# A two-layer LSTM and feed-forward kernel: recurrent weights in two fp16 parts instead of three bf16 parts

## Chip, cores and metric

One NeuronCore of a Trainium2 chip runs the whole program. The metric is the device time of one execution in microseconds (us); the median of three executions of the kernel before is 355.48 us.

## What is computed

The input x is 16 sequences of 128 steps of 128 numbers. Two blocks follow each other, each an LSTM and then a feed-forward part, with a residual sum around each:

```python
def step(carry, xw_t):                 # both LSTMs; h0 = cond_1024, c0 = 0
    prev_h, prev_c = carry
    preact = xw_t + prev_h @ Wh        # xw = x @ Wx + b; [16, 512]
    i, f, o, g = jnp.split(preact, 4, axis=1)
    next_c = sigmoid(f) * prev_c + sigmoid(i) * tanh(g)
    next_h = sigmoid(o) * jnp.tanh(next_c)
    return ((next_h, next_c), next_h)
x = x + L0_ffn(L0_lstm(x, cond))       # routing over 64 tiles, spline table, layer norm
x = x + L1_ffn(L1_lstm(x, cond))       # 64 units with 16 inner relus each
```

The recurrence is the point: step t of a layer needs h of step t-1, and 128 steps follow each other in each layer. The second layer needs the first block's result of the same step.

## The kernel before

**Chunks and rounds.** The 128 steps are cut into 16 chunks of 8 steps (128 tokens). The program is a list of 20 rounds, unrolled. In round r, layer 0 does chunk r, the first feed-forward part works on chunk r-1, layer 1 does chunk r-2 with a lag of two steps, and the second feed-forward part is on chunks r-3 and r-4. A round has 16 halves: an even half is one step of layer 0, an odd half one step of layer 1. In rounds 0 and 1 layer 0 is alone, in rounds 16 to 18 layer 1 is alone, and between them both run.

**Order.** There is no scheduler. Every engine walks the same halves and puts its share of the step first and then what tables such as `ROUTE_AT`, `RELU_AT` or `L1_X_AT` place into that half (`fill`). Engines execute in order, so an instruction that waits holds up all that stand behind it on its engine. Semaphores tie the engines together.

**One step of a layer.** TensorE adds the recurrent product to a PSUM bank that already holds bias and x @ Wx (`h_part`). ScalarE takes one tanh over the four gates of the step (`gate_tanh`; the sigmoids are tanhs of half the argument). VectorE mixes (`lstm_mix`, `lstm_cell`), ScalarE takes the tanh of the cell (`cell_tanh_`), VectorE writes h rounded to fp16, `h_high` (`lstm_h`), and again in fp32, `h_now` (`lstm_h_now`). GpSimd subtracts the two and gives the rest in fp16, `h_low` (`low_part`). So h is carried as two fp16 parts, scaled by 2^14 times 2.

**The recurrent product.** The weights `wh` are split into three bf16 parts, `whb`. With `h_high`, all three parts are multiplied for each of four gates, with `h_low` the first two: 12 and 8 pairs of a weight load and a 16-column matmul. The `h_high` pairs are issued as soon as `h_high` is there, the `h_low` pairs wait for GpSimd:

```python
for part in range(2):
    if part == 1:
        between()
    pe.wait_ge(part_ready[l][part], c.count(STEPS, s))
    for q, g in enumerate(GATE):
        for wp in range(3 - part):
            mm = pe.matmul(pre[l][p][:, q, s], whb[l][:, wp, g * D:(g + 1) * D], ...)
```

The first step of each layer takes h0 in three bf16 parts and 24 pairs.

**Around it.** `x_part` adds x @ Wx of one gate for the next chunk as an fp32 matmul of 128 columns (four per chunk and layer, two instructions each), on the banks that `set_bias` (ScalarE) has filled with the bias. `x_t` and `x1_t` are the transposed inputs, copied out of PSUM by ScalarE. The weights of layer 0 are split by VectorE before the first step; those of layer 1 in round 0 by ScalarE (`prepare_lstm1`, halves 3, 5, 7 and 9) and GpSimd (its `fill`, halves 7 and 11). VectorE's `set_up(n)` spreads the preparation of the feed-forward parts over the odd halves of rounds 0 and 1.

**Names.** Of the lines that the profile shows, L500 is the pair of the recurrent product (L491 in a layer's first step), L476 `x_part`, L394 `h_low`, L704 the gate tanh, L708 the cell's tanh, L940 and L947 the mixing, L953 `h_high`, L958 `h_now`, L669 and L699 the bias writes, L404 GpSimd's first subtraction for layer 1's weights, L421 the power that gives the layer norm's 1/sqrt (`rstd`), L413 and L621 the one-hot row and its transposition, L600 and L640 transpositions of tokens.

## Time and profile before

| what | value |
|---|---|
| median of 3 executions | 355.48 us (355.35 to 355.5) |
| the profiled execution's own time | 355.54 us |
| its span, first to last instruction | 353.7 us |
| granted TensorE clock, mean of the span | 1.000 of full |
| TensorE matmul / weight load busy | 83% / 72% |
| VectorE busy | 80% |
| ScalarE busy | 56% |
| GpSimd busy | 26% |
| chain that ended last: VectorE / TensorE / ScalarE / GpSimd | 44% / 26% / 14% / 6% |

How to read it: the profiled execution took 355.54 us, of which 353.7 us lie between its first and last instruction. Busy shares are averages over stretches with different limits. Matmuls are pipelined, and the ends that the profile gives them are modelled: a record of a matmul is about 0.18 us long, while the next starts some 0.03 us after it, so a busy TensorE is not one that could do no more. The chain follows the work back from the last instruction to what released it, and tells which engine's time counted.

### The profile page before, as it was taken

Reading aid. Unit: us, or ns where it says so; the run is one execution under the profiler, and the core shown is the slowest. Engines: PE = TensorE matmul, PEld = TensorE weight load, DVE = VectorE, ACT = ScalarE, POOL = GpSimd, SP = SyncE. Lnnn points to the kernel's source line nnn. Section 1 sums busy time; section 2 is a strip of 40 time slices with the busy share of each in tenths; the row PEclk is TensorE's granted clock in tenths of the full one; section 3 lists DMA queues with packets and bytes.
Section 4 is the critical chain, followed back from the end, with each engine's and each line's share of the span. In section 5 each row is a group of like instructions: output and inputs, shape, how many; then the busy total and the mean of one; then the engine's idle time right before and its main releaser. Section 6 shows DMA issues by size and latency. Waiting matters only on the chain.

```text
span 353.7 us, 14939 instructions
## 1 busy us (share of the span) xinstructions
PE 294.2 (83%) x5727; PEld 253.7 (72%) x5727; DVE 284.6 (80%) x1834; ACT 197.6 (56%) x859; POOL 92.5 (26%) x369
## 2 busy tenths in 40 slices
PE   5356789999999999999999999999999998766541
PEld 4344577879797878787878878797979786644430
DVE  3478677789888988898898989898988898876353
ACT  3423344566666666565656565666666665644444
POOL 2040214142323223322323231324132323221110
DMA  3310000000000000000000000000000000000000
GB/s 88 88 21 3 9 3 10 2 12 2 4 19 3 17 6 17 2 20 2 19 4 18 2 19 2 18 5 8 12 4 19 9 5 9 2 10 1 9 3 15
DMA packets 8256, 4.58 MB, mean 13 GB/s; under 512 B 2975, under 2 KB 7672, under 8 KB 8184
## 3 DMA queue, kind: packets, MB, share of 16 engines
q1 hardware_dynamic: 8024, 3.36, 3.7%
q8 instruction: 45, 0.74, 0.9%
q10 hardware_dynamic: 160, 0.27, 0.2%
q14 instruction: 27, 0.22, 0.2%
HBM read 2.57 MB, written 1.05 MB: 10 GB/s over the span
## 4 chain that ended last, share of the span: by engine, by line
DVE 44%; PE 26%; ACT 14%; POOL 6%; issue 6%; SPq 2%; DMA 1%; ACTq 0%; DVEq 0%
PE pre L500 17%; DVE mixed L940 8%; DVE gates L947 7%; PE pre L476 5%; ACT cell_tanh L708 5%; DVE h_high L953 5%; ACT gates L704 4%; DVE inner L1046 3%; ACT relus L716 3%; POOL rstd L421 3%; POOL one_hot L413 3%; DVE h_now L958 2%; DVE seg L984 2%; DVE gate_v L992 2%; DVE seg L988 2%
## 5 line engine op out<-in xcount | busy, mean ns | idle before, releaser
L500 PEld LDWEIGHTS pre<-h_high,whb 128*128 128x128 bf16 x3048 | 113.6, 107 | 66.8 <-DVE h_high L953 60.6
L500 PE MATMUL pre<-h_high,whb 128*128 128x16 f16 x3048 | 126.8, 177 | 31.6 <-DVE h_high L953 29.3
L394 POOL TENSOR_TENSOR h_low<-h_now,h_high 128x16 f16<-128x16 f32 x256 | 56.7, 221 | 238.7 <-DVE h_now L958 238.7
L708 ACT ACTIVATE cell_tanh<-gates 128x16 f32<-128x16 f32 x256 | 55.0, 215 | 91.7 <-DVE gates L947 87.8
L500 PE MATMUL pre<-h_low,whb 128*128 128x16 f16 x2032 | 95.6, 176 | 2.9 <-POOL h_low L394 2.9
L476 PE MATMUL pre<-x_t,wx 128*128 128x128 f32 x256 | 95.6, 485 | 1.0 <-ACT wx L674 0.6
L704 ACT ACTIVATE gates<-pre 128x64 f32<-128x64 f32 x256 | 55.1, 215 | 45.5 <-PE pre L500 38.5
L500 PEld LDWEIGHTS pre<-h_low,whb 128*128 128x128 bf16 x2032 | 74.9, 105 | 4.6 <-POOL h_low L394 4.3
L940 DVE SCALAR_TENSOR_TENSOR mixed<-gates 128x48 f32<-128x48 f32 x256 | 53.4, 209 | 26.3 <-ACT gates L704 20.3
L476 PEld LDWEIGHTS pre<-x_t,wx 128*128 128x128 f32 x256 | 63.7, 313 | 1.4 <-issue 0.7
L953 DVE TENSOR_TENSOR h_high<-mixed,cell_tanh 128x16 f16<-128x16 f32 x256 | 46.3, 181 | 19.4 <-ACT cell_tanh L708 14.0
L716 ACT ACTIVATE relus<-s,kb,kw 128x128 f32<-128x128 f32 x128 | 60.8, 482 | 0.0
L947 DVE SCALAR_TENSOR_TENSOR gates<-mixed 128x16 f32<-128x16 f32 x256 | 47.6, 186 | 5.8
L958 DVE TENSOR_TENSOR h_now<-mixed,cell_tanh 128x16 f32<-128x16 f32 x256 | 43.1, 168 | 0.0
L1046 DVE SCALAR_TENSOR_TENSOR inner<-relus,kw,inner 128x128 f32<-128x128 f32 x112 | 39.0, 348 | 1.0
L699 ACT ACTIVATE pre<-bias_q 128x256 f32<-128x256 f32 x62 | 22.7, 368 | 0.0
L590 PE MATMUL ps_d<-wout,inner 128*128 128x128 f32 x32 | 12.1, 483 | 4.5 <-DVE inner L1046 4.5
L621 PE MATMUL ps_b<-identb,one_hot 128*128 128x128 bf16 x16 | 4.2, 265 | 9.1 <-POOL one_hot L413 9.1
L590 PEld LDWEIGHTS ps_d<-wout,inner 128*128 128x128 f32 x32 | 8.1, 313 | 4.8 <-DVE inner L1046 4.8
L421 POOL TENSOR_TENSOR rstd<-var_eps,minus_half 128x1 f32<-128x1 f32 x16 | 9.5, 595 | 7.3 <-DVE var_eps L1078 7.3
L413 POOL TENSOR_TENSOR one_hot<-in_cluster,in_local 128x64 bf16<-128x64 f32 x32 | 8.7, 293 | 5.4 <-DVE in_local L1007 5.2
L621 PEld LDWEIGHTS ps_b<-identb,one_hot 128*128 128x128 bf16 x16 | 1.7, 104 | 10.3 <-issue 10.3
(165 smaller groups left out, 315.1 us busy)
## 6 DMA issues: line engine op xcount, KB each, us to landing
x_tok<-in_x SPq DMA_DIRECT2D x16, 64.0 KB
out_x<-o_tok SPq DMA_DIRECT2D x16, 64.0 KB
wh<-in_L_cond_Wh SPq DMA_DIRECT2D x2, 256.0 KB, 3.2
wx<-in_L_cond_Wx ACTq DMA_DIRECT2D x1, 256.0 KB, 3.9
wx<-in_L_cond_Wx SPq DMA_DIRECT2D x1, 256.0 KB, 4.1
beta<-in_L_ffn_norm_beta SPq DMA_DIRECT2D x1, 64.0 KB, 3.0
gamma<-in_L_ffn_norm_gamma SPq DMA_DIRECT2D x1, 64.0 KB, 3.7
table<-in_L_ffn_directions SPq DMA_DIRECT2D x2, 32.0 KB, 2.3
```

Of the source, the lines that this page charges most:

```text
L394: nc.gpsimd.tensor_tensor(h_low[l][p][:, now], h_now[l][:, :], h_high[l][p][:, now], ALU.subtract).then_inc(part_ready[l][1], 1)
L476: pe.matmul(bank, wx[l][:, g * D:(g + 1) * D], src[:, :], start=False, stop=False, skip_group_check=True)
L500: mm = pe.matmul(pre[l][p][:, q, s], whb[l][:, wp, g * D:(g + 1) * D], h_part_of(l, was, part, before), start=False, stop=True, skip_group ...
L699: nc.scalar.activation(pre[l][p][:, at].rearrange("d q s b -> d q (s b)"), bias_q[:, l, at].unsqueeze(2).to_broadcast([D, 2, TOK]), ACT.Id ...
L704: nc.scalar.activation(gates[l][:, IFO:IFO + 4], pre[l][c.parity][:, :, s], ACT.Tanh).then_inc(gates_ready[l], 1)
L708: nc.scalar.activation(cell_tanh[l][:, :], gates[l][:, CELL], ACT.Tanh, scale=0.5).then_inc(tanh_ready[l], 1)
L716: nc.scalar.activation(relus[:, j, :], s1[:, :], ACT.Relu, bias=kb1[:, j:j + 1], scale=kw1[:, j:j + 1]).then_inc(relus_ready, 1)
L940: nc.vector.scalar_tensor_tensor(out=mixed[l][:, :], in0=gates[l][:, IFO:IFO + 3], scalar=1.0, in1=gates[l][:, OPEN:CELL + 1:4], op0=ALU.a ...
L947: nc.vector.scalar_tensor_tensor(out=gates[l][:, CELL], in0=mixed[l][:, 2], scalar=0.5, in1=mixed[l][:, 1], op0=ALU.mult, op1=ALU.add).the ...
L953: nc.vector.tensor_tensor(h_high[l][c.parity][:, s * B:(s + 1) * B], mixed[l][:, 0], cell_tanh[l][:, :], ALU.mult).then_inc(part_ready[l][ ...
L958: nc.vector.tensor_tensor(h_now[l][:, :], mixed[l][:, 0], cell_tanh[l][:, :], ALU.mult).then_inc(h_ready[l], 1)
L1046: nc.vector.scalar_tensor_tensor(out=inner[:, :], in0=relus[:, j, :], scalar=kw2[:, j:j + 1], in1=inner[:, :], op0=ALU.mult, op1=ALU.add). ...
```

## The change

Each layer's recurrent weights are multiplied by a power of two, found on the chip from the largest absolute weight, and are then split into two fp16 parts. Everything that is added in the same PSUM bank (the bias, and x @ Wx by way of `x_t` and `x1_t`) is multiplied by the same power, `pre_scale`, and the gate tanh takes the inverse, `gate_scale`, as its scale. Both are tiles of one number per partition, where the gate tanh had no scale operand before. A step now has 8 pairs with `h_high` and 8 with `h_low`. The first step of a layer multiplies fp32 weights with fp32 h0, four matmuls.

The power for a layer is found so: VectorE takes the largest of each row, TensorE spreads the 128 row results over all partitions (`spread_max`), VectorE takes their largest, and a chain of operations on one number per partition leaves the scales. For layer 0 this stands ahead of the first step, for layer 1 in round 0. The diff, cut to its core:

```diff
-        whb = [sb(f"whb{l}", [D, 3, 4 * D], BF16) for l in range(2)]
+        whb = [sb(f"whb{l}", [D, 2, 4 * D], F16) for l in range(2)]
...
@@ GpSimd, fill
-                if r.first and (half, after) in ((7, 1), (11, 1)):
-
-                    pool.wait_ge(l1_scaled, 4 if half == 7 else 5)
-                    if half == 7:
-                        nc.gpsimd.tensor_tensor(wh[1][:, :], wh[1][:, :], whb[1][:, 0], ALU.subtract).then_inc(l1_rest, 1)
-                    else:
-                        nc.gpsimd.tensor_tensor(whb[1][:, 2], wh[1][:, :], whb[1][:, 1], ALU.subtract).then_inc(l1_w_ready, 1)
+                if r.first and (half, after) == (11, 1):
+
+                    pool.wait_ge(wh_high[1], 1)
+                    nc.gpsimd.tensor_tensor(whb[1][:, 1], wh[1][:, :], whb[1][:, 0], ALU.subtract).then_inc(wh_low[1], 1)
@@ TensorE, h_part
-                    pe.wait_ge(start_ready, 3)
-                    for part in range(3):
-                        for q, g in enumerate(GATE):
-                            for wp in range(3 - part):
-                                mm = pe.matmul(pre[l][p][:, q, s], whb[l][:, wp, g * D:(g + 1) * D], h0_parts[part],
-                                               start=False, stop=True, skip_group_check=True)
+                    pe.wait_ge(start_ready, 1)
+                    pe.wait_ge(wh_scaled[l], 2)
+                    for q, g in enumerate(GATE):
+                        mm = pe.matmul(pre[l][p][:, q, s], wh[l][:, g * D:(g + 1) * D], h0[:, :],
+                                       start=False, stop=True, skip_group_check=True)
...
-                            for wp in range(3 - part):
+                            for wp in range(2):
...
+            def spread_max(l):
+
+                pe.wait_ge(row_max_ready[l], 1)
+                pe.matmul(max_ps[l], row_max[l][:, :].to_broadcast([D, D]), ident[:, :], start=True, stop=True).then_inc(max_ps_ready[l], 1)
+
+            spread_max(0)
             pe.wait_ge(wx0_ready, 1)
             pe.wait_ge(xt_ready, 1)
             pe.wait_ge(bias_set[0], 1)
             for q in range(4):
                 x_part(0, 0, x_t[0], q)
-            pe.wait_ge(lstm0_w_ready, 1)
@@ TensorE, fill
+                if half == 5 and r.first:
+                    spread_max(1)
@@ ScalarE
-            act.wait_ge(bias_ready, 3)
+            act.wait_ge(w_lstm0_x, 16)
+            nc.scalar.activation(wx[0][:, 0:3 * D], wx[0][:, 0:3 * D], ACT.Identity, scale=0.5).then_inc(wx0_ready, 1)
             act.wait_ge(bank_open, 1)
+            act.wait_ge(bias_ready, 4)
...
-            nc.scalar.activation(x_t[0][:, :], turn_ps, ACT.Identity).then_inc(xt_ready, 1)
+            nc.scalar.activation(x_t[0][:, :], turn_ps, ACT.Identity, scale=pre_scale[0][:, :]).then_inc(xt_ready, 1)
...
                 if half == 7:
-                    nc.scalar.activation(wx[1][:, 0:3 * D], wx[1][:, 0:3 * D], ACT.Identity, scale=0.5).then_inc(l1_w_ready, 1)
+                    act.wait_ge(scale_ready[1], 1)
+                    nc.scalar.activation(wh[1][:, 0:3 * D], wh[1][:, 0:3 * D], ACT.Identity, scale=scale_ifo[1][:, :]).then_inc(wh_scaled[1], 1)
+                    nc.scalar.activation(wh[1][:, 3 * D:], wh[1][:, 3 * D:], ACT.Identity, scale=scale_g[1][:, :]).then_inc(wh_scaled[1], 1)
...
                 act.wait_ge(pre_ready[l], c.count(STEPS, s + 1))
-                nc.scalar.activation(gates[l][:, IFO:IFO + 4], pre[l][c.parity][:, :, s], ACT.Tanh).then_inc(gates_ready[l], 1)
+                nc.scalar.activation(gates[l][:, IFO:IFO + 4], pre[l][c.parity][:, :, s], ACT.Tanh,
+                                     scale=gate_scale[l][:, :]).then_inc(gates_ready[l], 1)
@@ VectorE
+            def find_scale(l, w_loaded, loads):
+
+                dve.wait_ge(w_loaded, loads)
+                nc.vector.tensor_reduce(row_max[l][:, :], wh[l][:, :], AX_X, ALU.max, apply_absolute_value=True).then_inc(row_max_ready[l], 1)
+
+            def set_scale(l):
+
+                dve.wait_ge(max_ps_ready[l], 1)
+                nc.vector.tensor_reduce(w_max[l][:, :], max_ps[l], AX_X, ALU.max).then_inc(scale_step[l], 1)
...
+                nc.vector.tensor_scalar(gate_scale[l][:, :], w_pow[l][:, :], 1.0 / W_SCALE, None, ALU.mult).then_inc(scale_step[l], 1)
+                dve.wait_ge(scale_step[l], 4)
+                nc.vector.reciprocal(pre_scale[l][:, :], gate_scale[l][:, :]).then_inc(scale_step[l], 1)
...
+                nc.vector.tensor_scalar(scale_g[l][:, :], pre_scale[l][:, :], 0.5 / H_SCALE, None, ALU.mult).then_inc(scale_ready[l], 1)
+                nc.vector.tensor_scalar(bias_q[:, l], bias_q[:, l], pre_scale[l][:, :], None, ALU.mult).then_inc(bias_ready, 1)
+
+            find_scale(0, w_lstm0, 16)
...
+            set_scale(0)
...
+                if n == 2:
+                    find_scale(1, w_lstm1, 32)
+                if n == 3:
+                    set_scale(1)
```

Two places show what the rows of an engine become. The first is TensorE in round 0, from step 2 of layer 0 to step 3. In it `part0_ready0` is the semaphore of layer 0's `h_high`, and L612 is the transposition of the next chunk's tokens (L600 before).

```order
19 L505 MATMUL pre_0<-h_high_0,whb 128x16 [waits part0_ready0]
20 L505 MATMUL pre_0<-h_high_0,whb 128x16 x7
21 L505 MATMUL pre_0<-h_low_0,whb 128x16 [waits part1_ready0]
22 L505 MATMUL pre_0<-h_low_0,whb 128x16 x7
23 L513 MATMUL ps_a<-ident,row_max 128x128 [waits row_max_ready1]
24 L612 MATMUL ps_b<-ident,x_tok 128x128 [waits xt_ready,x_loaded1]
25 L505 MATMUL pre_0<-h_high_0,whb 128x16 [waits part0_ready0]
```

A matmul with a wait of its own, row 23, now stands between the `h_low` pairs of one step and the `h_high` pairs of the next; before, only the transposition stood there, behind 12 and 8 pairs.

The second place is ScalarE in the same round, from the gate tanh of step 3 to that of step 4.

```order
18 L712 ACTIVATE gates<-pre_0,gate_scale 128x64 [waits pre_ready0]
19 L717 ACTIVATE cell_tanh<-gates 128x16 [waits cell_ready0]
20 L693 ACTIVATE wh<-wh,scale_ifo 128x384 [waits scale_ready1]
21 L694 ACTIVATE wh<-wh,scale_g 128x128
22 L712 ACTIVATE gates<-pre_0,gate_scale 128x64 [waits pre_ready0]
```

Rows 20 and 21, which wait for layer 1's scales, took the place of one row that waited for nothing (L690, the halving of `wx`).

## Rows read from the trace of the kernel before

**Rows 1.** The page: busy time and share of each engine.

```profile
PE 294.2 (83%) x5727; PEld 253.7 (72%) x5727; DVE 284.6 (80%) x1834; ACT 197.6 (56%) x859; POOL 92.5 (26%) x369
```

**Rows 2.** Chain of waits, shares by line: 11 to 50, 50 to 307, 307 to 344 us.

```profile
by line: PE pre L500 18.9%; DMA gamma<-in_L_ffn_norm_gamma 9.6%; DVE mixed L940 8.1%; issue 7.7%; ACT cell_tanh L708 6.9%; DVE h_high L953 5.8%; DVE gates L947 5.7%; ACT gates L704 5.7%; DVE csum L897 5.0%; PE pre L476 2.0%; DVE ranks L1002
...
by line: PE pre L500 15.9%; DVE mixed L940 9.1%; DVE gates L947 7.4%; PE pre L476 6.5%; issue 5.2%; ACT cell_tanh L708 4.9%; DVE h_high L953 4.5%; ACT gates L704 3.9%; DVE inner L1046 3.4%; POOL rstd L421 3.3%; POOL one_hot L413 3.0%; DVE h
...
by line: PE pre L500 30.4%; ACT gates L704 9.3%; issue 8.0%; DVE mixed L940 7.4%; DVE inner L1046 7.3%; DVE h_high L953 7.0%; DVE gates L947 4.9%; ACT cell_tanh L708 4.8%; ACT relus L716 4.2%; POOL rstd L421 1.6%; POOL one_hot L413 1.5%; DV
```

**Rows 3.** Timeline, layer 0 alone: start, length, instructions, [idle before <- releaser].

```profile
15.54 0.17 DVE L953 TENSOR_TENSOR h_high<-mixed,cell_tanh 128x16 f16<-128x16 f32 x1 [0.28 <-ACT cell_tanh L708]
...
15.77 0.49 PE L500 MATMUL pre<-h_high,whb 128*128 128x16 f16 x12 [0.96 <-DVE h_high L953]
15.88 0.21 POOL L394 TENSOR_TENSOR h_low<-h_now,h_high 128x16 f16<-128x16 f32 x1 [1.81 <-DVE h_now L958]
...
16.15 0.38 PE L500 MATMUL pre<-h_low,whb 128*128 128x16 f16 x8
```

**Rows 4.** Timeline of TensorE, both layers running, a group that came late.

```profile
191.63 0.51 PE L500 MATMUL pre<-h_high,whb 128*128 128x16 f16 x12
192.00 0.36 PE L500 MATMUL pre<-h_low,whb 128*128 128x16 f16 x8
```

**Rows 5.** Groups of ScalarE by form: count, busy us, mean ns of one, idle before.

```profile
L704 ACT ACTIVATE gates<-pre 128x64 f32<-128x64 f32 x256 | 55.1, 215 | 45.5 <-PE pre L500 38.5 <-PE pre L491 2.4
...
L736 ACT ACTIVATE tanhs<-ps_a,half_inv_temp 128x72 f32<-128x72 f32 x16 | 5.0, 314 | 0.1
...
L743 ACT ACTIVATE x_t<-ps_b 128x128 f32<-128x128 f32 x15 | 4.0, 266 | 0.0
L754 ACT ACTIVATE spline<-ps_c 128x65 f32<-128x65 f32 x16 | 3.6, 226 | 1.0 <-PE ps_c L533 0.5
```

**Rows 6.** Chain of waits in order of time, one round: start, length, what.

```profile
185.56 0.53 PE pre L500 x20
```

**Rows 7.** Timeline of the start, to layer 0's second step.

```profile
4.61 0.60 ACT L669 ACTIVATE pre<-bias_q 128x512 f32<-128x512 f32 x1 [1.12 <-PE pre L461]
...
5.98 0.18 PEld L470 LDWEIGHTS ps_c<-ident,cond 16*128 16x128 f32 x1 [0.22 <-DMA cond<-in_cond]
...
6.00 0.69 DVE L817 TENSOR_TENSOR whb<-wh,whb 128x512 bf16<-128x512 f32 x1
...
6.83 2.07 PE L476 MATMUL pre<-x_t,wx 128*128 128x128 f32 x8 [0.56 <-ACT wx L674]
...
8.48 0.63 PEld L491 LDWEIGHTS pre<-h,whb 128*128 128x128 bf16 x12
...
9.57 0.22 ACT L704 ACTIVATE gates<-pre 128x64 f32<-128x64 f32 x1 [2.40 <-PE pre L491]
...
11.51 0.37 PE L576 MATMUL ps_d<-ident,raw 64*128 64x64 f32 x1 [1.98 <-DMA gamma<-in_L_ffn_norm_gamma]
...
11.81 0.49 PE L500 MATMUL pre<-h_high,whb 128*128 128x16 f16 x12
```

**Rows 8.** Timeline of round 0, where layer 1's weights are prepared.

```profile
14.36 0.45 PE L600 MATMUL ps_b<-ident,x_tok 128*128 128x128 f32 x1
...
15.57 0.51 ACT L680 ACTIVATE wh<-wh 128x384 f32<-128x384 f32 x1
...
16.25 0.16 DVE L872 RECIPROCAL half_inv_temp<-temp 128x1 f32<-128x1 f32 x1
...
16.45 0.15 DVE L874 TENSOR_SCALAR half_inv_temp<-half_inv_temp 128x1 f32<-128x1 f32 x1
...
16.83 0.21 DVE L940 SCALAR_TENSOR_TENSOR mixed<-gates 128x48 f32<-128x48 f32 x1 [0.22 <-ACT gates L704]
...
18.04 1.20 POOL L404 TENSOR_TENSOR wh<-wh,whb 128x512 f32<-128x512 f32 x1
...
18.81 0.49 DVE L940 SCALAR_TENSOR_TENSOR mixed<-gates 128x48 f32<-128x48 f32 x1 [0.58 <-ACT gates L704]
```

More of the change, by code:

```diff
@@ L12 @@
 F16 = mybir.dt.float16
+I32 = mybir.dt.int32
 AX_X = mybir.AxisListType.X
@@ L26 @@
 H_SCALE = 2.0 ** 14
+W_SCALE = 2.0 * H_SCALE * 2.0 ** 13
 OPEN, IFO, CELL = 3, 4, 11
@@ L262, in build @@
         set_dve = sem("set_dve")
-        wx0_ready, lstm0_w_ready = sem("wx0_ready"), sem("lstm0_w_ready")
-        l1_scaled, l1_rest, l1_w_ready = sem("l1_scaled"), sem("l1_rest"), sem("l1_w_ready")
+        wx0_ready = sem("wx0_ready")
+        row_max_ready, max_ps_ready = [sem(f"row_max_ready{l}") for l in range(2)], [sem(f"max_ps_ready{l}") for l in range(2)]
+        scale_step, scale_ready = [sem(f"scale_step{l}") for l in range(2)], [sem(f"scale_ready{l}") for l in range(2)]
+        wh_scaled, wh_high, wh_low = [sem(f"wh_scaled{l}") for l in range(2)], [sem(f"wh_high{l}") for l in range(2)], \
+            [sem(f"wh_low{l}") for l in range(2)]
+        wx1_ready = sem("wx1_ready")
         identb_ready = sem("identb_ready")
@@ L496, in h_part @@
                             between()
+                        if c.first and s == 1 and part == 0:
+                            pe.wait_ge(wh_high[l], 1)
+                            pe.wait_ge(wh_low[l], 1)
                         pe.wait_ge(part_ready[l][part], c.count(STEPS, s))
                         for q, g in enumerate(GATE):
-                            for wp in range(3 - part):
+                            for wp in range(2):
                                 mm = pe.matmul(pre[l][p][:, q, s], whb[l][:, wp, g * D:(g + 1) * D],
@@ L691, in prepare_lstm1 @@
                 if half == 9:
-                    act.wait_ge(l1_rest, 1)
-                    nc.scalar.activation(whb[1][:, 1], wh[1][:, :], ACT.Identity).then_inc(l1_scaled, 1)
+                    act.wait_ge(wh_scaled[1], 2)
+                    nc.scalar.activation(whb[1][:, 0], wh[1][:, :], ACT.Identity).then_inc(wh_high[1], 1)
+                if half == 11:
+                    nc.scalar.activation(wx[1][:, 0:3 * D], wx[1][:, 0:3 * D], ACT.Identity, scale=0.5).then_inc(wx1_ready, 1)
             def set_bias(l, p, pair):
@@ L742, in fill @@
                     act.wait_ge(xt_ps_ready, r.count(1, 2))
-                    nc.scalar.activation(x_t[1 - p][:, :], turn_ps, ACT.Identity).then_inc(xt_ready, 1)
+                    nc.scalar.activation(x_t[1 - p][:, :], turn_ps, ACT.Identity, scale=pre_scale[0][:, :]).then_inc(xt_ready, 1)
                 if here == H_TOK_AT and c0.real:
@@ L756, in fill @@
                     act.wait_ge(x1t_ps_ready, c0.count(1, 1))
-                    nc.scalar.activation(x1_t[:, :], turn_ps, ACT.Identity).then_inc(x1t_ready, 1)
+                    nc.scalar.activation(x1_t[:, :], turn_ps, ACT.Identity, scale=pre_scale[1][:, :]).then_inc(x1t_ready, 1)
                 if here == S1_AT and c1.real:
@@ L804, in _ @@
             nc.vector.tensor_copy(bias_q[:, :, 3:4], turned_bias[:, :, 3:4]).then_inc(bias_ready, 1)
-            dve.wait_ge(w_lstm0, 16)
-            nc.vector.tensor_scalar(whb[0][:, 0, ifo], wh[0][:, ifo], 0.25 / H_SCALE, None, ALU.mult).then_inc(set_dve, 1)
-            count[0] += 1
-            first_part = done(nc.vector.tensor_scalar(whb[0][:, 0, g_], wh[0][:, g_], 0.5 / H_SCALE, None, ALU.mult))
-            dve.wait_ge(set_dve, first_part)
-            done(nc.vector.scalar_tensor_tensor(out=wh[0][:, ifo], in0=wh[0][:, ifo], scalar=0.25 / H_SCALE, in1=whb[0][:, 0, ifo],
-                                                op0=ALU.mult, op1=ALU.subtract))
@@ new lines, in _ @@
+            set_scale(0)
+            dve.wait_ge(scale_step[0], 6)
+            dve.wait_ge(scale_ready[0], 1)
+            nc.vector.tensor_scalar(wh[0][:, ifo], wh[0][:, ifo], scale_ifo[0][:, :], None, ALU.mult).then_inc(wh_scaled[0], 1)
+            nc.vector.tensor_scalar(wh[0][:, g_], wh[0][:, g_], scale_g[0][:, :], None, ALU.mult).then_inc(wh_scaled[0], 1)
+            dve.wait_ge(wh_scaled[0], 2)
+            nc.vector.tensor_copy(whb[0][:, 0], wh[0][:, :]).then_inc(wh_high[0], 1)
+            dve.wait_ge(wh_high[0], 1)
```

45 lines of the change are left out of this document (20 added, 25 removed).

## The prediction, made before the changed kernel ran

> **What bounds the kernel now.** I read the engines' busy shares first, then the chain of waits by stretch, then single steps in the timeline. By busy time TensorE and VectorE are near each other, 83% and 80% [rows 1], so neither share says what four fewer pairs a step are worth. The chain does: between 50 and 307 us, where both layers run, its largest line is the recurrent product with 15.9%, the rest being spread over VectorE, ScalarE and GpSimd; where layer 1 is alone the recurrent product has 30.4% [rows 2]. That looks like a case for fewer pairs. The timeline of one step says what the share is made of. `h_high` ends at 15.54 + 0.17 = 15.71, the 12 pairs start at 15.77, `h_low` ends on GpSimd at 15.88 + 0.21 = 16.09, and the eight pairs with `h_low` start at 16.15 [rows 3]. They start 0.06 us after GpSimd is done. The same 0.06 lies between `h_high` and its pairs, so it is the time of a semaphore, and **the low part waits for GpSimd, not for the 12 pairs**. Where both layers run, some groups come late because TensorE had other work: there 12 pairs take 192.00 - 191.63 = 0.37 us, 0.031 each [rows 4], with `h_low` long there.
>
> **The steady pairs.** Four pairs fewer are 4 x 0.031 = 0.12 us, but only for a group that started late. In a step on time, the low part could start at 15.77 + 8 x 0.031 = 16.02 and still has to wait for 16.15: gain 0. I looked through a round from 175.8 to 194.5 (18.7 us): of 16 groups, 9 start within 0.08 of their `h_high` and gain nothing; 7 start 0.12 to 0.49 late and free TensorE 0.06 to 0.12 earlier. Most of these are followed by a gate tanh that waits for ScalarE (a bias write) or by a mixing that waits for VectorE, and lose it again. Two carry it to the next step: the one behind the one-hot transposition, 20 pairs in 0.53 us on the chain [rows 6], which gives back 0.10, and the one at 191.63 [rows 4], which gives back 0.13. That is 0.23 a round.
>
> The Trainium skill has a larger price ("TensorE: Matmul & The Clock Gate", LDWEIGHTS): a weight load takes its columns divided by 1.2 ns, 107 ns for 128 columns, so four pairs would be 0.43 us, and the two places of a round would return 0.86. By that, the sum below would be 8.6 us lower. The trace disagrees for these loads: 12 of them fit into 0.37 us [rows 4].
>
> **The gate tanh.** It gets a scale operand from memory, 256 times. The row of before that has one is `tanhs`: 314 ns with 72 columns. Without one, 65 columns take 226 and the gate tanh, 64 columns, 215 [rows 5]. Seven columns more are worth little (128 columns take 266, 63 columns for 40 ns, so 5 ns). I take 0.09 us for the operand; the bounds are 0 (if it were fetched while the engine waits) and 0.099 (314 - 215). It lies right between TensorE and the mixing, on every step's loop. The Trainium skill gives the same price, 93 ns for each pointer operand ("ScalarE: Activation LUTs", What ACT_TABLE_LOAD costs), and the rows agree.
>
> Where one layer is alone, nothing covers it. From 11 to 50 us the gate tanhs have 5.7% of 39 us, 2.2 us or 10 of about 0.22; from 307 to 344, 9.3% of 37, 3.4 us or 15 [rows 2]. That is 10 x 0.09 = 0.9 and 15 x 0.09 = 1.35, less 0.1 in each for a late group: **+0.8 and +1.25**. Where both run, they have 3.9% of 257 us, 10 us; a piece there is 0.12 to 0.23 long, so some 55 in 13.7 rounds, four a round. Following the delay through the round, I find five that count (halves 5, 7, 9, 11 and 13; in the others the mixing comes later anyway, because VectorE has routing work, or the delay ends in ScalarE's slack): 5 x 0.09 - 0.01 (slack in half 5) - 0.23 = **+0.21 a round, 13.7 rounds: +2.9**.
>
> **The start of layer 0.** Before, `x_part` starts at 6.83 [rows 7]. Now it waits for bias and `x_t` in the new scale. `spread_max(0)` stands behind the transposition of cond, whose load starts at 5.98 [rows 7], so it ends at about 6.63 (0.45 for an fp32 matmul of 128 columns [rows 8]). The row maximum, 512 columns on VectorE, is done before: the nearest row takes 0.69 [rows 7]. Then VectorE's chain: the maximum of 128 (0.26), five dependent operations on one number at 16.45 - 16.25 = 0.20 each [rows 8], one more started 0.17 later, and the bias in 0.23, done at 8.1. ScalarE writes the bias (0.60 [rows 7], the next starts 0.1 before its end) and copies `x_t` (0.27 + 0.09 [rows 5]): `x_part` starts at 9.0, 2.2 later. Its end moves from 8.48 [rows 7] to 10.67. The first step then is four fp32 matmuls, eight instructions. Price from both sides: at most what `x_part` takes for as many, 8.48 - 6.83 = 1.65; at least eight loads of 0.18, the record of an fp32 load [rows 7], 1.44. I take 1.45, since 16 columns stream through in little time. The gate tanh starts at 10.67 + 1.45 + 0.2 = 12.3 instead of 9.57. But step 1 did not start when step 0 was done: its pairs wait until 11.81 behind the transposition of `raw`, whose data came at 11.51 [rows 7]. Now `h_high` comes at 13.5 and the pairs start at 13.6: **+1.8**. The split of the weights into fp16 ends near 9.8, under this.
>
> **Layer 1's scale in round 0.** Two waits are new, as the order of the change shows. (1) VectorE takes the row maximum after `h_now` of step 2, from 15.72 for about 0.68; TensorE's `spread_max(1)` waits for it ahead of the pairs of step 3, which started at 15.77 [rows 3]. With that matmul and the transposition that now runs behind it (0.45 a record [rows 8], some 0.15 of it beside the next one, so 0.3 each), the pairs start at 17.0, and do so late, so they save the 0.12 and GpSimd's wait. The mixing moves from 16.83 [rows 8] to 17.9, of which 0.09 is the operand, already counted: **+1.0**. With the bounds of a pass of 512 columns, 0.43 to 0.69, this is 0.8 to 1.0. (2) ScalarE waits at half 7 for `scale_ready`, 1.3 us of VectorE's chain as above after `h_now` of step 3 (its end stands 1.10 before the mixing at 18.81 [rows 8]), and then scales 384 and 128 columns, 0.51 + 0.09 [rows 8] and 0.30 + 0.09, before the gate tanh of step 4. That ends at 20.14, and the mixing comes at 20.16 instead of 18.81: 1.35 less the counted 0.09. GpSimd's first subtraction of 1.20 us is gone, beside which that mixing took 0.49 instead of 0.21: back 0.28. **+1.0**.
>
> **Small.** Layer 1's first step, in round 2, has 1.45 of fp32 in place of 24 pairs (0.7), but ScalarE's bias writes hold its gate tanh back anyway: **+0.1**. Of GpSimd's two subtractions for layer 1's weights one stays where it was, in half 11. `x_t` and `x1_t` are 0.09 longer and wait nowhere for it in a full round.
>
> **The sum.** 0.8 + 1.25 + 2.9 + 1.8 + 1.0 + 1.0 + 0.1 = 8.9 us (8.85). The profiled execution took 355.54, the median is 355.48, so the sum applies to either: **364.4 us**, 2.5% slower. Its own range: the start 1.3 to 2.6, the two waits 1.4 to 2.6, a round 0.0 to 0.45 (0 to 6.2 us), the rest 1.7 to 2.4: 360 to 368.5, as not all end on one side.
>
> **Rivals.**
> *TensorE's queue decides* (the faster side). If the low part followed the pairs rather than GpSimd, every group on the chain would lose a fifth. The recurrent product has 15.9% of 257, 18.9% of 39 and 30.4% of 37 us, 59.5 us in all; a fifth is 11.9. The overheads of start and round 0, 3.8, stay, and the tanh would hide in ScalarE's idle time: 355.5 - 11.9 + 3.8 = 347.4. It decides once a group starts more than about 0.18 behind its `h_high`. For it: 7 of 16 groups do start late. Against it: [rows 3]. 7%.
> *The operand is hidden.* Then the 0.09 falls away everywhere, the 0.23 a round stays (3.2), and start and round 0 cost 3.7 with layer 1's step: 355.5 + 3.7 - 3.2 = 356.0. For it: `tanhs` has no wait in front, so its row can't show the case of an engine that waits. Against: nothing shows a fetch ahead. 7%.
> *Every operand counts.* If the delays don't fall into slack, each layer pays 8 x 0.09 = 0.72 a round without any return: 13.7 x 0.72 = 9.9 in place of 2.9, 371.4. Against: VectorE was late for half of the mixings. 5%.
> My forecast keeps 81%.
>
> **How the numbers follow.** Predicted 364.4. The range reaches to 357 below, toward the hidden operand, and to 368.5 above; left out are the first two rivals, the third and the tails, some 2 in 10. What a measurement of this kernel can tell from no change is about 0.2%, 0.7 us. Faster by more: 7% and a part of the second rival, 0.09. Within: 0.04. Slower: 0.87.
>
> **What would show it.** Right: the gate tanh's mean at 305 to 310 ns; in a step of one layer alone, the low part still 0.06 behind `h_low`, with TensorE idle between 8 and 8 pairs, and a period 0.09 us longer than before; a full round of 18.9 us; step 1's pairs near 13.6; two new waits in round 0, of TensorE for VectorE's row maximum and of ScalarE for the scales. Wrong: a period for a layer alone that is as before or shorter, a gate tanh of 215 ns, or rounds under 18.5.

## The result, and the profile after

The changed kernel takes 369.17 us (369.11 to 369.65, 4 executions) against 355.42 for the kernel before: ratio 1.039, interval 1.0372 to 1.0408. It is slower, as forecast, but by 13.75 us where the sum had 8.9, and 0.7 us above the upper end of the range. The profiled execution took 369.65 us with a span of 367.8, 14.1 more than before, at a granted clock of 1.0 throughout. The differences below are those of the two spans.

The page of after, engines (against [rows 1]):

```profile
PE 294.0 (80%) x4683; PEld 235.2 (64%) x4683; DVE 289.8 (79%) x1848; ACT 220.6 (60%) x857; POOL 91.2 (25%) x368
```

1044 matmuls are gone, and TensorE's busy time is the same, because the records overlap: in a step of one layer alone the two groups of pairs cover 0.76 us before, from 15.77 to 16.53 [rows 3], and 0.77 after, from 16.56 to 17.33 (shown below). ScalarE has 23 us more.

Groups by line of after: count, busy us, mean ns of one, idle before and its releasers.

```profile
L712 ACT ACTIVATE gates<-pre,gate_scale 128x64 f32<-128x64 f32 x256 | 78.2, 305 | 37.7 <-PE pre L505 30.5 <-PE pre L493 3.6
...
L968 DVE SCALAR_TENSOR_TENSOR mixed<-gates 128x48 f32<-128x48 f32 x256 | 56.4, 220 | 34.5 <-ACT gates L712 29.0
```

The gate tanh costs 305 ns instead of 215 [rows 5]: 0.09, on every step, whether ScalarE had to wait for its input or not. The mixing has a mean of 220 ns (209 before), though its own code did not change. That is the first sign of what the prediction missed.

The chain of waits of after, shares by line, 50 to 320 us, and 320 to 358 us, where layer 1 is alone:

```profile
by line: PE pre L505 13.0%; DVE mixed L968 10.9%; ACT gates L712 7.5%; DVE gates L975 7.1%; issue 6.9%; PE pre L479 5.9%; DVE inner L1074 4.6%; DVE h_high L981 4.3%; ACT cell_tanh L717 4.1%; ACT pre L707 3.7%; POOL rstd L424 3.1%; POOL one_
...
by line: PE pre L505 27.7%; ACT gates L712 12.7%; issue 8.8%; DVE mixed L968 7.9%; DVE inner L1074 7.2%; DVE h_high L981 6.8%; DVE gates L975 4.8%; ACT cell_tanh L717 4.7%; ACT relus L725 3.1%; POOL rstd L424 1.6%; POOL one_hot L416 1.5%; D
```

Where both layers run, the gate tanh went from 10 us of the chain (3.9% of 257, [rows 2]) to 20 (7.5% of 270) and the mixing from 23 to 29, while the recurrent product fell from 41 to 35. Where layer 1 is alone, the gate tanh went from 3.4 us (9.3% of 37) to 4.8 (12.7% of 38).

**One step of a layer alone**, timeline of after (against [rows 3]):

```profile
16.33 0.17 DVE L981 TENSOR_TENSOR h_high<-mixed,cell_tanh 128x16 f16<-128x16 f32 x1 [0.28 <-ACT cell_tanh L717]
...
16.56 0.38 PE L505 MATMUL pre<-h_high,whb 128*128 128x16 f16 x8 [1.31 <-DVE h_high L981]
...
16.67 0.22 POOL L400 TENSOR_TENSOR h_low<-h_now,h_high 128x16 f16<-128x16 f32 x1 [1.86 <-DVE h_now L986]
...
16.95 0.38 PE L505 MATMUL pre<-h_low,whb 128*128 128x16 f16 x8
```

`h_low` ends at 16.67 + 0.22 = 16.89 and its pairs start at 16.95: 0.06 behind GpSimd, as with 12 pairs ahead of it. The step gained nothing from the four fewer pairs.

**Where the time is lost.** I followed the start of the gate tanh of the same step through both traces:

| up to | before | after | later by | in this stretch | predicted |
|---|---|---|---|---|---|
| round 0, step 1 | 12.55 | 15.29 | 2.74 | start 2.7 | 1.8 |
| round 2, step 0 | 45.29 | 51.08 | 5.79 | two waits 2.3, operand 0.8 | 2.0, 0.8 |
| last step with both layers | 305.70 | 318.37 | 12.67 | layer 1's first step 0.4, rounds 6.5 | 0.1, 2.9 |
| end of the span | 353.7 | 367.8 | 14.1 | 1.4 | 1.25 |

The large gap is in the full rounds. ScalarE's timeline of before, the gate tanh of step 0 in rounds 4 and 15:

```profile
82.09 0.22 ACT L704 ACTIVATE gates<-pre 128x64 f32<-128x64 f32 x1 [0.19 <-PE pre L500]
...
288.11 0.22 ACT L704 ACTIVATE gates<-pre 128x64 f32<-128x64 f32 x1 [0.19 <-PE pre L500]
```

In after, the first of them starts at 89.27 and the second is:

```profile
300.31 0.31 ACT L712 ACTIVATE gates<-pre,gate_scale 128x64 f32<-128x64 f32 x1
```

Eleven rounds in 206.02 and 211.04 us: a round went from 18.73 to 19.19, +0.46 where +0.21 was forecast.

**What the rounds hold.** In half 11 of a full round GpSimd computes `x_beta` (L437, L440 after) beside layer 1's mixing. Timeline of before:

```profile
207.80 0.21 DVE L940 SCALAR_TENSOR_TENSOR mixed<-gates 128x48 f32<-128x48 f32 x1
207.82 0.50 POOL L437 TENSOR_TENSOR x_beta<-x_tok,beta 128x128 f32<-128x128 f32 x1
...
208.11 0.24 DVE L947 SCALAR_TENSOR_TENSOR gates<-mixed 128x16 f32<-128x16 f32 x1
```

and of after, the same place:

```profile
217.90 0.45 POOL L440 TENSOR_TENSOR x_beta<-x_tok,beta 128x128 f32<-128x128 f32 x1
217.96 0.45 DVE L968 SCALAR_TENSOR_TENSOR mixed<-gates 128x48 f32<-128x48 f32 x1
...
218.52 0.17 DVE L975 SCALAR_TENSOR_TENSOR gates<-mixed 128x16 f32<-128x16 f32 x1
```

Before, the mixing starts 0.02 us ahead of GpSimd and takes 0.21. After, the gate tanh ends 0.09 later, the mixing starts 0.06 behind GpSimd and takes 0.45: it ends 0.06 behind GpSimd's end. There are 13 such long mixings, one in each round with both layers but the first of the 14; before there was none outside the start. The Trainium skill ("GPSIMD Engine Reference", Specifications) says that GpSimd shares its SBUF interfaces with VectorE, with contention for VectorE instructions that have two SBUF inputs; the mixing has two, and the trace agrees: 0.45 against 0.21.

**Start**, timeline of after (against [rows 7]):

```profile
6.17 0.80 PE L513 MATMUL ps_a<-ident,row_max 128*128 128x128 f32 x2
...
7.08 0.29 DVE L823 TENSOR_REDUCE w_max<-ps_a 128x1 f32<-128x128 f32 x1 [0.62 <-PE ps_a L513]
...
8.61 0.60 ACT L683 ACTIVATE pre<-bias_q 128x512 f32<-128x512 f32 x1 [2.79 <-DVE bias_q L836]
...
9.60 0.55 PE L479 MATMUL pre<-x_t,wx 128*128 128x128 f32 x1 [2.63 <-ACT x_t L686]
...
11.23 1.83 PEld L493 LDWEIGHTS pre<-h,wh 128*128 128x128 f32 x8
...
13.20 0.31 ACT L712 ACTIVATE gates<-pre,gate_scale 128x64 f32<-128x64 f32 x1 [3.31 <-PE pre L493]
...
14.57 0.36 PE L505 MATMUL pre<-h_high,whb 128*128 128x16 f16 x8 [1.11 <-DVE h_high L981]
```

`spread_max(0)` is an fp32 product, two instructions, and takes 0.80; I had priced it by a transposition, one instruction, at 0.45 [rows 8]. `x_part` starts at 9.60, not 9.0; the spread is 0.35 of that. The first step takes 13.20 - 11.23 = 1.97 to its gate tanh, not 1.65. Step 1's pairs start at 14.57, not 13.6.

**Round 0**, timeline of after, the two waits:

```profile
18.59 0.68 DVE L818 TENSOR_REDUCE row_max<-wh 128x1 f32<-128x512 f32 x1
...
19.32 0.79 PE L513 MATMUL ps_a<-ident,row_max 128*128 128x128 f32 x2 [1.99 <-DVE row_max L818]
...
20.12 0.41 PE L505 MATMUL pre<-h_high,whb 128*128 128x16 f16 x8
...
23.34 0.61 ACT L693 ACTIVATE wh<-wh,scale_ifo 128x384 f32<-128x384 f32 x1 [1.54 <-DVE scale_g L835]
```

Both waits are there, of TensorE for the row maximum and of ScalarE for the scales. From the gate tanh of step 2 to that of step 3 the changed kernel falls 1.45 us further behind, 1.36 without the operand, where 1.0 was forecast: this spread takes 0.79, where 0.3 was put in. The second wait cost 1.0 net, as forecast.

### The profile page after: what moved, and what is told of

Read it like the earlier page. It is cut to its first block, busy times and chain, and to the rows that moved or that the text cites. A ratio compares the mean times of both kernels' runs of the same rounds, so it can differ in the third digit from the quotient of the medians.

```text
span 367.8 us, 12899 instructions
## 1 busy us (share of the span) xinstructions
PE 294.0 (80%) x4683; PEld 235.2 (64%) x4683; DVE 289.8 (79%) x1848; ACT 220.6 (60%) x857; POOL 91.2 (25%) x368
## 4 chain that ended last, share of the span: by engine, by line
DVE 44%; PE 24%; ACT 18%; issue 7%; POOL 6%; DMA 1%; ACTq 0%; DVEq 0%
PE pre L505 14%; DVE mixed L968 10%; ACT gates L712 8%; DVE gates L975 6%; PE pre L479 5%; DVE h_high L981 4%; DVE inner L1074 4%; ACT cell_tanh L717 4%; ACT pre L707 3%; ACT relus L725 3%; POOL rstd L424 2%; POOL one_hot L416 2%; DVE h_now L986 2%; DVE seg L1012 2%; DVE seg L1016 1%
## 5 line engine op out<-in xcount | busy, mean ns | idle before, releaser
L505 PEld LDWEIGHTS pre<-h_high,whb 128*128 128x128 f16 x2032 | 83.3, 108 | 79.1 <-DVE h_high L981 72.6
L505 PE MATMUL pre<-h_high,whb 128*128 128x16 f16 x2032 | 99.3, 178 | 39.7 <-DVE h_high L981 39.7
L712 ACT ACTIVATE gates<-pre,gate_scale 128x64 f32<-128x64 f32 x256 | 78.2, 305 | 37.7 <-PE pre L505 30.5
L505 PEld LDWEIGHTS pre<-h_low,whb 128*128 128x128 f16 x2032 | 74.1, 106 | 20.8 <-POOL h_low L400 6.2
L968 DVE SCALAR_TENSOR_TENSOR mixed<-gates 128x48 f32<-128x48 f32 x256 | 56.4, 220 | 34.5 <-ACT gates L712 29.0
L975 DVE SCALAR_TENSOR_TENSOR gates<-mixed 128x16 f32<-128x16 f32 x256 | 46.6, 182 | 5.8
```

Of the source, the lines that this page charges most:

```text
L712: nc.scalar.activation(gates[l][:, IFO:IFO + 4], pre[l][c.parity][:, :, s], ACT.Tanh, scale=gate_scale[l][:, :]).then_inc(gates_ready[l], 1)
L968: nc.vector.scalar_tensor_tensor(out=mixed[l][:, :], in0=gates[l][:, IFO:IFO + 3], scalar=1.0, in1=gates[l][:, OPEN:CELL + 1:4], op0=ALU.a ...
L975: nc.vector.scalar_tensor_tensor(out=gates[l][:, CELL], in0=mixed[l][:, 2], scalar=0.5, in1=mixed[l][:, 1], op0=ALU.mult, op1=ALU.add).the ...
```

## The experiments

All times stand beside executions of the kernel before on the same chip, with medians of 355.51 to 355.66 us. A mixing or a cell update is called long from 0.3 us on. "Round" is the length of a full one, measured between the same two gate tanhs as above.

### 1. `x_beta` out of the mixing's way

In both kernels, GpSimd's `x_beta` moves from behind half 10's second place to half 8:

```diff
-TILE_AT, RSTD_AT, KEEP_AT, X_BETA_AT = (7, 0), (11, 0), (8, 1), (10, 1)
+TILE_AT, RSTD_AT, KEEP_AT, X_BETA_AT = (7, 0), (11, 0), (8, 1), (8, 0)
```

In the changed kernel:

> The changed kernel with one number moved: GpSimd's x_beta (x plus beta, 128x128, 0.45 us) stands in half 8 ahead of h_low instead of half 10 behind it. Theory (collision): in half 11 of each full round the mixing started 0.06 us after x_beta and took 0.45 us instead of 0.21, because VectorE and GpSimd get in each other's way; in half 8 VectorE is idle for 0.4 us. All 13 mixings of half 11 go back to 0.21 and the time falls by 13 x 0.20 to 0.26, to 365.8 to 366.6. Rival (the operand alone makes the rounds longer, the long mixing only fills a wait): no change, 369.2.

In the kernel before:

> The kernel before with the same number moved. There the mixing of half 11 started 0.02 us ahead of x_beta and took 0.21; only the cell update behind it was 0.24 instead of 0.17. Theory (collision): at most 13 x 0.07 = 0.9 faster, 354.5 to 355.4. Rival (half 8 is simply the better place for it, whatever the gate tanh does): 2 to 3 us faster, as in the changed kernel.

Measured: the changed kernel 365.76 us (365.42 to 365.96), ratio 1.0288 (1.0273 to 1.0304); long mixings 13 to 1; a round 18.93. The kernel before 354.42 (354.0 to 354.52), ratio 0.9969 (0.9957 to 0.998), a round 18.64. The edit gives the changed kernel 3.4 us and the other 1.1; both come out less than 0.1 us below their ranges, and neither rival holds. The surplus of a round falls from 0.46 to 0.28: the collision holds 0.18 of the 0.25 that the forecast missed, and nothing but the place of one GpSimd operation was changed.

### 2. The operand alone, the pairs alone

The gate tanh's scale as a number, with the rest of the change in place. The two powers are written in for these weights and are used by this instruction alone:

```diff
+W_POW = [0.25, 2.0]
...
-                                     scale=gate_scale[l][:, :]).then_inc(gates_ready[l], 1)
+                                     scale=W_POW[l] / W_SCALE).then_inc(gates_ready[l], 1)
```

> The changed kernel with the gate tanh's scale as a number in the instruction (the power for these weights, 0.25 and 2.0, written in) instead of a tile; everything else, the search for the scale included, stays. Theory (operand): the gate tanh is back at 215 ns, the single-layer stretches lose 0.7 + 1.35, the full rounds go below those of before by the 0.23 of the pairs: 355.4 + 2.7 (start) + 2.35 (two waits in round 0) + 0.3 (layer 1's first step) - 3.0 = 357.8, range 357 to 361. Rival (the cost of the rounds is in the fp16 pairs or in the PE queue): rounds stay at 19.2 us, 366 or more.

And the kernel before with a tile of ones as the scale of the gate tanh:

```diff
-                                     pre[l][c.parity][:, :, s], ACT.Tanh)
+                                     pre[l][c.parity][:, :, s], ACT.Tanh,
+                                     scale=gate_one[:, :])
```

> The kernel before with one thing added: the gate tanh takes a scale from a tile of ones. Twelve and eight bf16 pairs stay. Theory (operand and collision): 0.9 where layer 0 is alone, 1.4 where layer 1 is alone, and 0.5 to 0.7 a full round, as the late groups return nothing: 364 to 367. Rival (an operand is fetched while the engine waits): 355.4.

Measured: the first 354.60 us (354.01 to 354.77), ratio 0.9971 (0.996 to 0.9981), 3.2 below its expectation and under its range; a round 18.29. The second 365.17 (365.16 to 365.29), ratio 1.0274 (1.0258 to 1.0289); a round 19.27. Groups by line of the two, in this order:

```profile
L713 ACT ACTIVATE gates<-pre 128x64 f32<-128x64 f32 x256 | 55.5, 217 | 41.9 <-PE pre L506 33.1 <-PE pre L494 3.6
```

```profile
L706 ACT ACTIVATE gates<-pre,gate_one 128x64 f32<-128x64 f32 x256 | 78.2, 306 | 41.2 <-PE pre L502 32.6 <-PE pre L493 2.4
```

A scale from a tile, with one memset at the start and nothing else, costs the old kernel 9.7 us, and it has 13 long mixings in the rounds with both layers. Without it the change would be a wash: the pairs would pay for the start and round 0.

A third way to the pairs: the changed kernel with a third part of zeros, so 12 and 8 pairs again.

```diff
-        whb = [sb(f"whb{l}", [D, 2, 4 * D], F16) for l in range(2)]
+        whb = [sb(f"whb{l}", [D, 3, 4 * D], F16) for l in range(2)]
...
-                            for wp in range(2):
+                            for wp in range(3 - part):
```

> The changed kernel with 12 pairs for h_high again: a third fp16 part of the weights that is all zeros. Nothing else changes but GpSimd's two memsets at the start. This prices the four pairs in the changed kernel. Theory (the low part waits for GpSimd): single-layer steps don't change; a full round is longer by the 0.1 to 0.25 that late groups carry on, so 370.5 to 372.5. Rival (the TensorE queue decides): every group on the chain pays 0.12, 10 us or more, 379 or more.

Measured: 371.99 us (371.67 to 372.27), ratio 1.0459 (1.0444 to 1.0475), a round 19.37. Four pairs a step are worth 2.8 us in the changed kernel, 0.18 a round. Where layer 1 is alone they are worth nothing: six steps in a row of layer 1 take 12.51 us in the changed kernel and 12.50 in this one.

This kernel and the old one with the tile of ones both have 20 pairs and a gate tanh with a tile, yet their rounds are 19.37 and 19.27. Over the eleven rounds the difference arises between the gate tanhs of halves 14 and 15 (0.09 on average, 0.01 in all the others). There ScalarE copies `x1_t`, which the profile shows as `x_t`. Timeline of the old kernel with the tile of ones:

```profile
197.20 0.31 ACT L706 ACTIVATE gates<-pre,gate_one 128x64 f32<-128x64 f32 x1
197.51 0.28 ACT L760 ACTIVATE x_t<-ps_b 128x128 f32<-128x128 f32 x1
...
198.17 0.31 ACT L706 ACTIVATE gates<-pre,gate_one 128x64 f32<-128x64 f32 x1
```

and of the one with a third part, the same place:

```profile
203.56 0.32 ACT L714 ACTIVATE gates<-pre,gate_scale 128x64 f32<-128x64 f32 x1
203.87 0.37 ACT L768 ACTIVATE x_t<-ps_b,pre_scale 128x128 f32<-128x128 f32 x1
...
204.62 0.30 ACT L714 ACTIVATE gates<-pre,gate_scale 128x64 f32<-128x64 f32 x1
```

The copy with its scale from a tile is 0.09 longer, and the gate tanh comes after 1.06 us instead of 0.97. The prediction had this term at nothing.

### 3. The two, without `x_beta`'s collision

Experiment 1's edit in both kernels of experiment 2. The old kernel with the tile:

> The kernel before with a scale tile of ones in the gate tanh, and x_beta in half 8. With x_beta in half 10 the tile cost 0.54 us a full round (18.73 to 19.27), and in half 12 of each the gate tanh fell back by 0.26 at once, as in the changed kernel. Theory (0.17 to 0.26 of it is the mixing that runs into x_beta): the tile costs 0.3 a round here and the time is 365.2 - 13 x 0.26 = 361.8, range 361 to 362.7. Rival (the operand costs 0.54 by itself, x_beta's place is worth the 0.08 a round it is worth without the tile): 364.1.

The changed one without it:

> The changed kernel with the gate tanh's scale written into the instruction, and x_beta in half 8. Theory: without the operand there is no long mixing to remove, x_beta's place is worth what it is worth in the kernel before (1.1 us): 353.5, range 353 to 354. So 16 pairs without the operand are 0.4 a round better than 20, collision or not. Rival (the 0.44 that the pairs gave without the operand came from x_beta's collision too): 354.6 or above, or below 352.

Measured: 361.95 us (361.87 to 362.08), ratio 1.0182 (1.0167 to 1.0197); and 353.51 (353.25 to 353.6), ratio 0.9943 (0.9928 to 0.9958). The lengths of a round, in brackets with `x_beta` in half 8:

| | number as scale | tile as scale | the tile costs |
|---|---|---|---|
| 20 pairs | 18.73 (18.64) | 19.27 (19.04) | 0.54 (0.39) |
| 16 pairs | 18.29 (18.24) | 19.19 (18.93) | 0.90 (0.69) |
| 16 in place of 20 give | 0.44 (0.41) | 0.09 (0.11) | |

Pairs and operand don't add up. With the operand, 16 pairs give 0.1 a round; without it, four times that. `x_beta` isn't the reason, as the brackets show the same. The rows are the old and the changed kernel, so that `x1_t`'s tile is in the lower one: the four pairs alone are worth 0.18 beside the operand (19.37 to 19.19), and 0.48 where no tile is left (18.73 to 18.25, experiment 5).

### 4. The second collision

In half 9, GpSimd's `x_keep` lies beside layer 1's cell update. Timeline of before:

```profile
186.53 0.45 POOL L429 TENSOR_TENSOR x_keep<-x_tok,ffn_const 128x128 f32<-128x128 f32 x1
...
186.66 0.35 DVE L947 SCALAR_TENSOR_TENSOR gates<-mixed 128x16 f32<-128x16 f32 x1
```

The changed kernel with a number as scale, same place:

```profile
188.81 0.17 DVE L976 SCALAR_TENSOR_TENSOR gates<-mixed 128x16 f32<-128x16 f32 x1
188.81 0.49 POOL L433 TENSOR_TENSOR x_keep<-x_tok,ffn_const 128x128 f32<-128x128 f32 x1
```

The kernel before has 16 cell updates of 0.3 us and more, the changed one 15, this one 1. So 16 pairs bring the update ahead of `x_keep`, and the operand puts it back. If that is so, the kernel before must gain the same without any change of pairs, by `x_keep` issued earlier:

```diff
-TILE_AT, RSTD_AT, KEEP_AT, X_BETA_AT = (7, 0), (11, 0), (8, 1), (10, 1)
+TILE_AT, RSTD_AT, KEEP_AT, X_BETA_AT = (7, 0), (11, 0), (8, 0), (10, 1)
```

> The kernel before with one number changed: GpSimd's x_keep (128x128, 0.45 us) stands in half 8 ahead of h_low, where VectorE is idle, instead of behind it. In the kernel before, the cell update of half 9 starts in the middle of x_keep in 14 rounds and takes 0.35 us instead of 0.17; in the changed kernel without the operand it starts first and takes 0.17. Theory (this second collision is what the pairs gained beyond the 0.23 I had found): the 14 long cell updates go, 14 x 0.17 = 2.4 less, 353.1, range 352.6 to 354. Rival (the update is long but not on the path): 355.5.

Measured: 353.23 us (353.14 to 353.35), ratio 0.9931 (0.9914 to 0.9947), a round 18.56, long cell updates 16 to 2. The update in the timeline of this kernel:

```profile
205.37 0.17 DVE L947 SCALAR_TENSOR_TENSOR gates<-mixed 128x16 f32<-128x16 f32 x1
```

That is 0.17 a round out of the 0.3 by which the pairs' worth differs with and without the operand. A third collision lies one operation earlier, between the mixing of half 9 and GpSimd's `h_low`. Before:

```profile
186.35 0.22 POOL L394 TENSOR_TENSOR h_low<-h_now,h_high 128x16 f16<-128x16 f32 x1 [0.79 <-DVE h_now L958]
186.38 0.25 DVE L940 SCALAR_TENSOR_TENSOR mixed<-gates 128x48 f32<-128x48 f32 x1
```

The changed kernel with a number as scale:

```profile
188.56 0.21 DVE L969 SCALAR_TENSOR_TENSOR mixed<-gates 128x48 f32<-128x48 f32 x1
188.61 0.23 POOL L401 TENSOR_TENSOR h_low<-h_now,h_high 128x16 f16<-128x16 f32 x1 [0.79 <-DVE h_now L987]
```

The kernel before, the same with `x_keep` moved, and the changed one have 14 mixings of 0.24 to 0.26 there; the changed one with a number has none. That would be another 0.04 a round; no run changes it alone. The rest, some 0.09, was not taken apart.

### 5. What the search for the power costs

No search: the scales of both layers are written as constants for these weights, `x_part` and the split no longer wait for it, and the gate tanh keeps its operand. The row maximum, `spread_max` and `set_scale` are left out. The core of the edit:

```diff
+                nc.gpsimd.memset(gate_scale[l][:, :], W_POW[l] / W_SCALE).then_inc(const_ready, 1)
+                nc.gpsimd.memset(pre_scale[l][:, :], W_SCALE / W_POW[l]).then_inc(const_ready, 1)
...
-                if half == 5 and r.first:
-                    spread_max(1)
...
-                    act.wait_ge(scale_ready[1], 1)
+                    act.wait_ge(w_lstm1, 32)
```

> The changed kernel without the search for the power: all scale tiles are filled with the powers for these weights by memset, spread_max and the reductions are gone, the gate tanh still takes its scale from the tile. Theory: the start falls by the 1.8 us that x_part came too late (the fp32 first step stays), the two waits of round 0 by 2.35, the rounds stay: 369.2 - 4.2 = 365.0, range 364.3 to 366. Rival (the fp32 first step makes most of the late start): 366.5 or more.

The same with numbers as the scales of the gate tanh and of `x_t` and `x1_t`:

> The pairs alone: as the kernel without the search, and the gate tanh, x_t and x1_t take their scales as numbers in the instruction. What is left of the change is 16 pairs instead of 20, the split into fp16 and the fp32 first step. Theory: 355.4 + 0.3 (layer 1's first step) + 0 to 0.5 (layer 0's) - 13 x 0.23 = 352.7, range 351.5 to 354.5. Rival (TensorE's queue decides once the operand is gone): a fifth of the recurrent product's share of the chain, 345 or less. Rival (pairs are worth nothing): 355.4 to 356.

Measured: 364.94 us (364.75 to 365.16), ratio 1.026 (1.0243 to 1.0277), a round 19.22, as expected; and 349.05 (349.0 to 349.15), ratio 0.9815 (0.9801 to 0.983), a round 18.25. That is 3.7 below its expectation and under its range. Start and round 0 are back: the gate tanh of step 1 starts at 12.74 with the tile and that of step 5 at 21.06, against 12.55 and 20.83 before and 15.29 and 26.21 in the changed kernel. So the search costs the changed kernel 4.2 us, and without it step 1 comes only 0.19 later than before, fp32 first step and all, as before it had to wait for `raw`. Between the two kernels here nothing differs but operands of ScalarE: 15.9 us. And six steps of layer 1 alone, in the second kernel without any operand, take 11.98 us, against 11.96 before: the pairs are worth nothing there either.

### 6. Layer 1's preparation where it waits less

`spread_max(1)` moves from half 5 to 7, ScalarE's part from halves 7, 9 and 11 to 9, 11 and 13, GpSimd's subtraction from 11 to 13:

```diff
-                if half == 5 and r.first:
+                if half == 7 and r.first:
                     spread_max(1)
...
-                if half == 7:
+                if half == 9:
                     act.wait_ge(scale_ready[1], 1)
```

> The changed kernel with layer 1's preparation in later halves: spread_max(1) in TensorE's half 7 instead of 5, ScalarE's scaling, rounding and halving in 9, 11 and 13 instead of 7, 9 and 11, GpSimd's subtraction in 13. The two waits of round 0 (step 3 for the row maximum 1.4, step 4 for the scales 1.3) go away on TensorE and ScalarE; VectorE's own 0.68 and its chain of 1.3 stay ahead of the two mixings, 0.4 and 0.9. Theory: 1.1 less, 368.1, range 367.2 to 368.6. Rival (VectorE's chain is what delays step 4, the waits of the others are beside it): 369.

Measured: 367.40 us (367.3 to 367.55), ratio 1.0334 (1.0317 to 1.0351). 1.8 of the 2.3 us of the two waits are gone, where 1.1 was expected.

### 7. The power in h

The last kernel keeps the search and drops the operand. A fixed scale, 2 to the 27th, goes into the bank, so the gate tanh takes a number. The power goes into h, by a tile that the mixing reads anyway; the sides that read h take the inverse, once in rounds 0 and 1. It holds for weights below 4, beyond which `h_high` would leave fp16; the powers of these weights are 0.25 and 2. The edits of 1 and 6 are in it.

```diff
+                nc.vector.tensor_scalar(gates[l][:, OPEN], gates[l][:, OPEN], h_pow[l][:, :], None, ALU.mult).then_inc(scale_step[l], 1)
+                nc.vector.tensor_scalar(h0s[l][:, :], h0[:, :], h_pow[l][:, :], None, ALU.mult).then_inc(start_ready, 1)
...
-                                     scale=gate_scale[l][:, :]).then_inc(gates_ready[l], 1)
+                                     scale=1.0 / PSUM_SCALE).then_inc(gates_ready[l], 1)
```

> A version that keeps the search on the chip and has no operand in the gate tanh: the weights are scaled as in the changed kernel, and h takes the rest, so that the PSUM bank always has the scale 2^27. h's scale is in the tile that opens the output gate (it was 2^14 there), the gate tanh, bias and x_t have numbers. Later weights that undo h's scale take it from a tile in the preparation. Layer 1's preparation in the later halves, x_beta in half 8. Holds while the largest weight is below 4. Theory: rounds of 18.2 (0.5 under before), the start later by 0.5 to 0.8 for step 1, round 0 by 1.3 to 1.6, layer 1's first step 0.3: 355.6 - 13 x 0.5 + 2.5 = 351.5, range 350 to 352.5. Rival (the search costs as much as in the changed kernel, 5 us): 354 or more.

Measured: 349.41 us (348.92 to 349.83), ratio 0.9828 (0.9814 to 0.9843), a round 18.17. Faster than both kernels, by 6.1 and 19.8 us, with the power still found on the chip. It is 2.1 below its expectation and 0.6 under the range: the rounds are 0.56 shorter than before, where 0.5 was expected, over 13.7 rounds where 13 were counted. Two of the four executions have a mean granted clock of 0.52 on record, 348.92 and 349.12 us, and were no longer than the two at 1.0, 349.69 and 349.83; only one at 1.0 was traced, so what those records mean stays open.

## Why the prediction was right in direction and wrong in size

**The pairs of a step on time: right.** The low part still starts 0.06 behind `h_low`, and TensorE idles between 8 and 8 pairs. The rival in which TensorE's queue decides is out: four pairs are worth nothing in six steps of layer 1 alone, with the operand (12.51 and 12.50) or without (11.98 and 11.96). By the Trainium skill's price ("TensorE: Matmul & The Clock Gate", LDWEIGHTS) four pairs would be 0.43 us, 0.86 a round; the run with a third part (after_20) has 0.18 a round.

**The gate tanh's operand: right in price, and shown alone.** 305 against 215 ns in the changed kernel, 306 in the old one with a tile of ones. It isn't hidden while the engine waits: the shortest of 256 is 293 ns. Layer 0 alone 0.8 for 0.8, layer 1 alone 1.4 for 1.25.

**The round: the step that failed.** The forecast was 5 x 0.09 - 0.01 - 0.23 = +0.21; measured is +0.46. One change after another, the gate tanh's tile costs 0.54 (forecast 0.44), of which `x_beta`'s collision is 0.15 (forecast 0); `x1_t`'s tile costs 0.09 (forecast 0, as it "waits nowhere"); and the four pairs give 0.18 (forecast 0.23): +0.45. With `x_beta` out of the way in both kernels the surplus is 0.28, so there the collision counts 0.18.

Two steps failed, then. The smaller is `x1_t`: it holds nobody up as a wait, but it stands ahead of a cell tanh and a gate tanh on ScalarE. The larger is the collision. I followed the delay as a thing that either counts or falls into slack, and kept the length of every instruction. Half 11 was one of the five that counted, at 0.09. The mixing there stood 0.02 us ahead of GpSimd's `x_beta`, so 0.09 later it ran into it and took 0.24 more. The row that could have warned me was on the list: the mixing of 0.49 beside GpSimd's 1.20 [rows 8], which I used for round 0 alone. Over 13.7 rounds the surplus of 0.25 is 3.4 us, of the 5.2 by which the sum was short.

Some of what came near is luck. The terms don't add up: taken with 16 pairs, the gate tanh's tile costs 0.90 a round, or 0.69 without `x_beta`'s collision, and the pairs, taken without any tile, give 0.48. And the places are only partly those that were named. In the old kernel with the tile and without the collision, the gate tanh falls back, on the average of eleven rounds, between halves 2 and 3, 6 and 7, 7 and 8, 8 and 9, 11 and 12 (0.09, 0.08, 0.05, 0.04, 0.09); halves 9 and 13, which were counted, add 0.01 and nothing. Of the pairs' two returns, that of the group at 191.63 is there (0.11 for 0.13); the one behind the one-hot transposition is 0.08 for 0.10, and 0.07 of it is lost again by the next half, while 0.06 comes back in half 0, where none was forecast. (These three are the differences between after_20 and the changed kernel.)

**The start: mis-sized,** 2.7 for 1.8: the fp32 spread of the maximum (0.80 for 0.45) and the first step in fp32 (1.97 for 1.65), both above the value that I took. That is 0.9. The start at 2.7, the round at 0.46 and the rest at 2.6 all lie above the upper ends that the terms of the range had (2.6, 0.45 and 2.4).

**The two waits: right** in place and kind, 2.3 for 2.0; the first was short by the fp32 spread (1.36 for 1.0). **Layer 1's first step** was 0.4 for 0.1.

The rival in which every operand counts gave 371.4, 2.2 us from the result, but not by what the runs show: it has 0.72 a round by delays alone and no return from the pairs. In the old kernel the tile costs 0.54 with a collision in it and 0.39 without. Beside 16 pairs it does cost 0.69 and more, but there the long cell updates come back with it (1 to 15), and the pairs return 0.18.

The forecasts for the kernels without the operand, after_imm and const_imm_all, failed by 3.2 and 3.7 us for a like reason: I took the pairs at their 0.23 a round, and without the operand the second collision vanishes too. What is left open is some 0.09 a round of the pairs' larger worth without the operand.
